# Loading the ramp of the mask centres ahead of the second image chunk, and moving a variance pass ahead of the distances

**Profiler page.** How to read it: one execution, slowest core, us unless ns; L and a number is a source line. 1 busy time by engine, 2 the same in 40 slices (tenths; PEclk the granted TensorE clock), 3 DMA queues, 4 the chain that set the end, 5 groups by cost and what they waited for, 6 DMA issues and landing times. The chain is left out here.

```text
span 799.1 us, 11619 instructions; the slowest of 8 cores (791.7 to 799.1 us)
## 1 busy us (share of the span) xinstructions
PE 731.3 (92%) x4268; PEld 501.9 (63%) x4268; DVE 706.7 (88%) x660; ACT 549.8 (69%) x1136; POOL 1.8 (0%) x5
## 2 busy tenths in 40 slices
PE   5999999999999999989899999999864689799999
PEld 4998865556675555766467655577521357457787
DVE  4664779999999999999999999999999999999633
ACT  5168976578786847777899836587685775577562
POOL 0000000000000000000000000000000000000000
PEclk8899999999999999999999999999797889999999
DMA  7800025323501561135123532611035205410001
GB/s 224 234 1 1 32 75 175 137 61 134 169 21 48 174 213 63 60 132 171 24 83 109 192 111 82 219 63 41 22 103 211 82 21 203 160 61 21 1 21 41
DMA packets 30484, 79.84 MB, mean 100 GB/s; under 512 B 7558, under 2 KB 13262, under 8 KB 30170
## 3 DMA queue, kind: packets, MB, share of 16 engines
q1 hardware_dynamic: 29676, 78.37, 30.1%
q10 hardware_dynamic: 752, 0.73, 0.3%
HBM read 42.84 MB, written 6.55 MB: 62 GB/s over the span
## 5 line engine op out<-in xcount | busy, mean ns | idle before, releaser
L1957 DVE TENSOR_TENSOR_SCAN hb<-da,hb 128x1570 f32<-128x1570 f32 (+1 forms) x80 | 271.9, 3420 | 1.0 <-ACT da L1589 0.6
L1025 PE MATMUL ps<-pad,conv_w 128*128 128x392 f32 x432 | 152.3, 496 | 0.0
L1091 PE MATMUL ps<-xt,up_k 123*121 123x256 f32 (+2 forms) x512 | 146.8, 419 | 4.1 <-ACT xt L1453 3.4
L1127 PEld LDWEIGHTS ps<-down_k,ys 121*128 121x128 f32 x1152 | 140.8, 192 | 11.7 <-issue 6.9
L1127 PE MATMUL ps<-down_k,ys 121*128 121x121 f32 (+2 forms) x1152 | 144.3, 275 | 0.0
L1978 DVE TENSOR_TENSOR hb<-hb,c_t 128x3136 f32<-128x3136 f32 (+1 forms) x47 | 140.5, 2997 | 0.1
L1463 ACT ACTIVATE ys<-ps 121x512 f32<-121x512 f32 x144 | 84.2, 593 | 65.0 <-PE ps L1091 59.7
L1025 PEld LDWEIGHTS ps<-pad,conv_w 128*128 128x128 f32 x432 | 80.5, 190 | 60.3 <-issue 7.9
L1589 ACT ACTIVATE da<-dx_t,a_neg 128x784 f32<-128x784 f32 x128 | 114.0, 940 | 5.5 <-DVE hb L1957 3.9
L1927 DVE TENSOR_TENSOR hb<-dx_t,b_t 128x3136 f32<-128x3136 f32 x32 | 109.2, 3416 | 2.5 <-PE ps L1232 1.5
L1091 PEld LDWEIGHTS ps<-xt,up_k 123*121 123x121 f32 x512 | 80.4, 185 | 35.5 <-ACT ys L1463 8.7
(11 more groups left out here) (246 smaller groups left out, 816.7 us busy)
## 6 DMA issues: line engine op xcount, KB each, us to landing
dx_t<-dx SPq DMA_DIRECT2D x32, 784.0 KB, 5.4
b_t<-scr SPq DMA_DIRECT2D x36, 392.0 KB, 4.5
c_t<-scr SPq DMA_DIRECT2D x36, 392.0 KB, 4.3
dx_t<-dx SPq DMA_DIRECT2D x14, 196.0 KB, 2.7
xa<-in_x SPq DMA_DIRECT2D x6, 392.0 KB, 4.5
xb<-xs SPq DMA_DIRECT2D x3, 784.0 KB, 6.3
out<-xb SPq DMA_DIRECT2D x6, 392.0 KB, 2.5
conv_w<-in_conv_w SPq DMA_DIRECT2D x2, 1152.0 KB, 8.5
```

The source lines that it names most:

```text
L1025: mm = nc.tensor.matmul(out, conv_w[:, c, tap, m * P:(m + 1) * P], pad[:, c, r0:r0 + HH // 2, tap % 3:tap % 3 + WW], start=False, stop=(i ...
L1091: mm = nc.tensor.matmul(out[0:KP, at:at + len(tiles) * P], up_k[1 - p][0:KP + 2, 4 * a + b, :], x16[0:KP + 2, pa[0]:pa[-1] + 1:2, pb[0]:pb ...
L1127: mm = nc.tensor.matmul(img(ps[:, reg, 0:17 * WW])[:, h + h0:h + h1, w + w0:w + w1], ys[0:KP, y % NY, at + n * P:at + (n + 1) * P], down_k ...
L1957: nc.vector.tensor_tensor_scan(h, a, b, 0.0, ALU.mult, ALU.add).then_inc(scan_done, 1)
```

**Timings so far.**

| what | value |
|---|---|
| time, median of 3 | 801.48 us |
| profiled execution | 801.03 us, span 799.1 us on the slowest core |
| spans of the 8 cores | 791.7 to 799.1 us |
| TensorE matmul busy | 731.3 us (92%) |
| VectorE busy | 706.7 us (88%) |
| ScalarE busy | 549.8 us (69%) |

**Computes.**

```python
def _get_mu(x):                      # x: the group-normed image
    sumX = jnp.maximum(x.sum((2, 3)), 1e-09)
    mu_x = jnp.maximum(jnp.round((ix * x).sum((2, 3)) / sumX), 1.0)   # ix = 1..28 over rows
    mu_y = jnp.maximum(jnp.round((iy * x).sum((2, 3)) / sumX), 1.0)   # iy = 1..28 over columns
...
    m = jnp.abs(posX - mu_x[:, :, None, None]) + jnp.abs(posY - mu_y[:, :, None, None])
    m = 1.0 - m * mask_weight.reshape(1, depth, 1, 1)
    m = jnp.maximum(m, -1.0)
    m = jnp.where(filt.reshape(1, depth, 1, 1) == 1.0, m, 1.0)
...
x = x + _L0_conv_ref(_gn(x), ...)    # mask, relu, conv 256 -> 256, bias
x = x + _L1_conv_ref(_gn(x), ...)    # upsample, clamp, downsample
x = x + _L2_conv_ref(_gn(x), ...)    # state-space scans
x = x + _L3_conv_ref(_gn(x), ...)    # upsample, clamp, downsample
```

**Change tried.** The ramp gets its own semaphore and is sent ahead of the second image chunk. The early constants shrink to filt, mask weight and grid, in that order, and the convolution's bias goes with the late loads, for which the first ScalarE eviction of the convolution (ws) now waits. VectorE's two products that fold filt into the mask weight become a step of their own (mw) after the first chunk's ramp sums and scaling. On ScalarE the second chunk's variance pass stands ahead of the first chunk's distances.

```diff
--- before.py
+++ after.py
@@ -229,7 +229,7 @@
 """
 
 ACT_ORDER = """
-gp.0.0@0 gq.0.0@0 gv.0.0@0 gp.0.1@0 ga.0.0@0 gn.0.0@0 gq.0.1@0 dist.0@0 gv.0.1@0 relu.0@0 ga.0.1@0 gn.0.1@0 dist.1@0
+gp.0.0@0 gq.0.0@0 gv.0.0@0 gp.0.1@0 ga.0.0@0 gn.0.0@0 gq.0.1@0 gv.0.1@0 dist.0@0 relu.0@0 ga.0.1@0 gn.0.1@0 dist.1@0
 relu.1@0 gp.0.1@1 ws.0@0 ws.1@0 gq.2.0@0 gv.2.0@0 ga.2.0@0 gq.0.1@1 gv.0.1@1 gn.2.0@0 gp.5.1@3 gp.5.0@3 gp.0.0@1
 tc.1.0.0@0 ws.2@0 tc.1.0.1@0 gp.4.0@2 lk.1.0.0@0 gp.4.1@2 ws.3@0 tc.1.0.2@0 tc.1.0.3@0 lk.1.0.1@0 lk.1.0.2@0
 lk.1.0.3@0 gq.2.1@0 gv.2.1@0 lk.1.0.4@0 ga.2.1@0 gq.4.0@2 gn.2.1@0 lk.1.0.5@0 lk.1.0.6@0 tc.1.1.0@0 tc.1.1.1@0
@@ -281,7 +281,7 @@
 
 
 DVE_ORDER = """
-mr.0.0@0 mr.1.0@0 mz.0@0 ms.0@0 mc.0@0 mb.0@0 md.0@0 mx.0@0 mr.0.1@0 wv.0@0 mr.1.1@0 ms.1@0 mz.1@0 mc.1@0 fold@0
+mr.0.0@0 mr.1.0@0 mz.0@0 mw@0 ms.0@0 mc.0@0 mb.0@0 md.0@0 mx.0@0 mr.0.1@0 wv.0@0 mr.1.1@0 ms.1@0 mz.1@0 mc.1@0 fold@0
 mb.1@0 md.1@0 mx.1@0 wv.1@0 ww.0@0 wu.0@0 wu.1@0 ww.1@0 wa.0@0 wb.0@0 wa.1@0 bias@0 wb.1@0 kron.0@0 wa.2@0 wb.2@0
 kron.1@0 wa.3@0 wb.3@0 cap.1.0.0@0 cap.1.0.1@0 kron.2@0 cap.1.0.2@0 cap.1.0.3@0 kron.3@0 cap.1.0.4@0 cap.1.0.5@0
 cap.1.0.6@0 cap.1.0.7@0 cap.1.0.8@0 fin.1.0.0@0 cap.1.1.0@0 fin.1.0.1@0 fin.1.0.2@0 cap.1.1.1@0 cap.1.1.2@0 mr.0.0@2
@@ -480,6 +480,7 @@
 
         s_means = sem("s_means")
         s_early = sem("s_early")
+        s_ramp = sem("s_ramp")
         s_conv = [sem(f"s_conv{c}") for c in range(NC)]
         s_load = sem("s_load")
         s_factors = sem("s_factors")
@@ -504,10 +505,7 @@
         raw_in = vb[:, 0:CH]
         raw_c1 = dx[:, 0:P]
         means = [(group_mean[:, :], t["group_mean"]), (ident[:, :], t["ident"])]
-        early = [
-            (ramp[:, :], t["ramp"]), (grid[:, :], t["grid"]),
-            (conv_b[:, :], t["conv_b"]), (neg_mw[:, :], t["mask_w"]), (filt[:, :], t["filt"]),
-        ]
+        early = [(filt[:, :], t["filt"]), (neg_mw[:, :], t["mask_w"]), (grid[:, :], t["grid"])]
         factors = [
             (raw_dt[:, 0:6 * P], t["dt_parts"]), (raw_in, t["in_x"]), (in_b[:, :], t["in_b"]), (raw_c1, t["c1_w"]), (c_b[:, :], t["c_b"]),
         ]
@@ -515,7 +513,7 @@
             (chan_mean[:, :], t["chan_mean"]), (chan_dev[:, :], t["chan_dev"]), (sel[:, :], t["sel"]),
             (in_w[:, :, P:2 * P], t["in_z"]),
             (c23_w[:, :, :, :], t["c23_w"]), (out_w[:, :], t["out_w"]), (out_b[:, :], t["out_b"]),
-            (bc_w[:, :, :], t["bc_w"]), (bc_low[:, :, :], t["bc_low"]), (dt_b[:, :], t["dt_b"]), (a_neg[:, :, :], t["al"]), (dvd[:, :, :], t["dvd"]),
+            (conv_b[:, :], t["conv_b"]), (bc_w[:, :, :], t["bc_w"]), (bc_low[:, :, :], t["bc_low"]), (dt_b[:, :], t["dt_b"]), (a_neg[:, :, :], t["al"]), (dvd[:, :, :], t["dvd"]),
             (ln_g[:, :], t["ln_g"]), (ln_b[:, :], t["ln_b"]),
             (up_k[0][KP:KP + 2, :, :], t["bias_on"][0]), (up_k[1][KP:KP + 2, :, :], t["bias_on"][1]),
             (xt[KP:KP + 2, :, :, :], t["bias_rows"]),
@@ -930,6 +928,7 @@
                 load(0, 0)
                 for dst, src in means:
                     sp.dma_start(dst, src).then_inc(s_means, 16)
+                sp.dma_start(ramp[:, :], t["ramp"]).then_inc(s_ramp, 16)
                 load(0, 1)
                 for dst, src in early:
                     sp.dma_start(dst, src).then_inc(s_early, 16)
@@ -1400,6 +1399,8 @@
 
                 def ws(s, g):
 
+                    if g == 0:
+                        act.wait_ge(s_load, 16 * len(loads))
                     act.wait_ge(conv_sum, g + 1)
                     if g >= 2:
                         act.wait_ge(wino_mixed, 2 * (g - 1))
@@ -1673,8 +1674,10 @@
                     nc.vector.memset(zero[:, :], 0.0).then_inc(s_set, 1)
                     nc.vector.memset(cst[:, 0:1], GN_EPS).then_inc(s_set, 1)
                     nc.vector.memset(cst[:, 1:2], LN_EPS).then_inc(s_set, 1)
+
+                def mw(s):
+
                     dve.wait_ge(s_early, 16 * len(early))
-
                     nc.vector.tensor_scalar(filt[:, :], filt[:, :], 1.0, -1.0, ALU.is_equal, ALU.mult).then_inc(s_set, 1)
                     dve.wait_ge(s_set, 4)
                     nc.vector.tensor_tensor(neg_mw[:, :], neg_mw[:, :], filt[:, :], ALU.mult).then_inc(s_set, 1)
@@ -1788,7 +1791,7 @@
                     if s == 0:
 
                         if c + a == 0:
-                            dve.wait_ge(s_early, 16 * len(early))
+                            dve.wait_ge(s_ramp, 16)
                         dve.wait_ge(gn_act[k][c], gn_at(k, s, 1))
                         image = img(x_of(s)[:, c, :])
                     else:
@@ -2040,7 +2043,7 @@
                     nc.vector.scalar_tensor_tensor(out=y1[:, :], in0=y1[:, :], scalar=bias_sum[:, 0:1], in1=z_of_sample(s),
                                                    op0=ALU.add, op1=ALU.mult).then_inc(gated, 1)
 
-                do = {"kron": kron, "fold": fold, "bias": bias, "md": md, "mr": mr, "mz": mz, "ms": ms, "mc": mc, "mb": mb, "mx": mx,
+                do = {"mw": mw, "kron": kron, "fold": fold, "bias": bias, "md": md, "mr": mr, "mz": mz, "ms": ms, "mc": mc, "mb": mb, "mx": mx,
                       "wu": wu, "wv": wv, "ww": ww, "wa": wa, "wb": wb, "x3": x3, "cap": cap, "fin": fin, "both": both, "sp4": sp4, "dl": dl, "db": db, "sc": sc, "hc": hc, "hca": hca,
                       "mix": mix, "gate": gate, "pregate": pregate, "close": close}
                 constants()
```

**Effect.** About level: a run takes 0.24% less time than it did.

The kernel takes 799.47 us (median of 20 runs, 797.47 at the lowest) against 801.49 us before, 20 runs as well. The ratio is 0.9976, 95% interval 0.9968 to 0.9985: some 2 us faster. Now and then an execution of any of these kernels runs some per cent longer on one half of the chip; the ratios, the mean spans and the times of the experiments leave those out. The profiled execution took 801.01 us, above that median, so the trace is read for its steps and not for its total.

A forecast was written before the change was run, and what follows sets the result against it. It took the start-up chain, the first 45 us, as the bound: 3.3 us gained if the clock falls, about 5.5 if it holds; leaning to holding, less a little for later waits, 4.2 us. Predicted 797.3 us, range 795.2 to 800.2.

The forecast's parts named there:

- VectorE's chain about 2.2 us forward, bounded by the normalized sum: Start-up on VectorE: with the ramp alone in front, the chunk's total starts about 2.2 us earlier, then waits for ScalarE.
- The variance matmul at about 10.9 us: Start-up on TensorE: second chunk's variance pass runs ahead of the distances from about 9.8, its matmul at about 10.9, before 14.72.
- The clock would hold once that idle stretch was gone: TensorE before the convolution: without its 3.46 us idle the clock doesn't fall; gain about 5.5 us, or 3.3 if it falls.
- The convolution's first 60 matmuls in about 10 us at full clock: Start of image 0's convolution on TensorE: first 60 records take about 10 us if the clock holds, instead of 12.72.
- The gain read from one core: Convolution start on the profiled core: from 20.00 to 16 to 17 us, giving 3.3 us even if the clock falls.
- Head start kept to the end, but for a little: From the convolution's start to the end: only a little head start is lost to later waits, leaving 4.2 us.
- The late loads don't hold ScalarE: ScalarE's first convolution eviction: late constants with conv_b should have landed at about 36 us; landing after 37 would give 803.5 us.

**Why the prediction was right in its direction and wrong in its size.**

The forecast was 797.3 us, 4.2 us faster; the kernel became 2.0 us faster (801.49 to 799.47 us, ratio 0.9976, interval 0.9968 to 0.9985). Main cause of the outcome: the two moves bring VectorE's first ramp sum forward from 8.8 to 6.5 us and TensorE's second variance matmul from 13.8 to 11.9 us (averages of the eight cores), and the end follows the start; but about half of that head start is lost in front of the convolution, where TensorE now waits for the last of the factor loads, so that the convolution starts only 1.1 us earlier, at 17.3 instead of 18.4. It then runs partly at half clock as before: its first 60 matmuls take 12.4 us on average in both kernels, so nothing is gained there.

- **VectorE's chain about 2.2 us forward, bounded by the normalized sum: right.** The total moved from 12.01 us on the core profiled before to 9.94 on the one after, with a wait of 0.93 us for ScalarE's normalized image just ahead of it.
- **The variance matmul at about 10.9 us: nearly.** It came at 11.7 on the slowest core and 11.9 on average; ScalarE's pass ran at 10.00 as forecast, and TensorE's filler in front of the matmul lasted until it.
- **The clock would hold once that idle stretch was gone: failed, and this is the step that the size hung on.** A new idle stretch took its place, for the last factor load: 0.3 to 3.3 us on the eight cores, 3.25 on the slowest. On it the granted clock read 1.00 at 14 to 16 us, 0.63 at 16 to 18 and 0.50 at 18 to 22.5. The forecast named the factor loads as what holds the start, and didn't draw from it that TensorE would idle again. Seven of the eight cores took 12.0 to 13.3 us for the convolution's first 60 matmuls, and only one 11.1, the time at full clock. With two more filler steps in the wait the clock stayed at 1.00 on seven of eight cores, the matmuls with folded weights began at 28.6 us instead of 29.6, and the ratio was 0.9969. With the factor loads sent ahead of the convolution weights and two filler steps between the factor matmuls and the convolution, all eight cores had the full clock there, and the kernel took 797.48 us, beside 800.05 us of the changed kernel and 800.97 us of the kernel before on the same chip. That is near the forecast time, but its gain, 2.9 us by the ratio of 0.9964, is still under the forecast 4.2, so the wait and the clock aren't the whole of the miss.
- **The convolution's first 60 matmuls in about 10 us at full clock: mis-sized.** With the factor loads ahead and two filler steps in front of the convolution they took 11.1 us on every core, and TensorE waited 0.4 to 0.6 us for VectorE's folded bias between them. The forecast had read 16 matmuls in a stretch of 2.5 us. Those of core 7 before reach over both edges of that stretch:

```profile
24.77 2.93 PE L1056 MATMUL ps<-dx_t,conv_w 128*128 128x196 f32 x16
```

That is 0.18 us for each, and 11.0 us for 60. Against the 12.72 us of that core a clock that holds was worth 1.7 us, and not 2.7.
- **The gain read from one core: mis-sized.** The core of the profile before was the latest of the eight, with its convolution at 20.0 us where the average was 18.4, and 3.3 us is what the forecast gave it even if the clock fell; the clock fell, and the kernel gained less than that. That very core did gain 3.3 us up to the first kernel product (44.36 to 41.09). But another core, core 5, was now the late one, at 43.75. Over the eight the product moved from 42.4 to 41.5 us in the first profile and to 41.4 in a second. The measured time and the mean span of the cores (796.4 to 794.6 us on one chip) moved by somewhat more, about 2 us. Why isn't shown; a profile is a single execution, its kernel product spreads by some 1.2 us from core to core, and the one before was early, with a mean span of 794.5 us.
- **Head start kept to the end, but for a little: right.** From VectorE's first kernel product, with which it builds the second layer's weights, to the last instruction 749 to 756 us pass on every core of every kernel tried. The two edits together, which moved the product 1.6 us forward, shortened the mean span by 1.8 us.
- **The late loads don't hold ScalarE: right for this change.** Its first convolution eviction came at 40.2 us on the slowest core, after TensorE, not after a load. The margin is small: with the filler in the wait a chunk of image 1 landed only at 38.3 us on one core, and ScalarE waited for it.

Of the two halves neither did it alone. With the variance pass moved and the ramp left, the ratio was 0.9992 (0.9982 to 1.0002); with the ramp sent ahead and the variance pass left, 0.9998 (0.9988 to 1.0007). Their shares in the mean span, 1.6 and 1.2 us, add up to more than the whole change's 1.9, so they seem to overlap, as they would where both run into the same loads; with errors of 0.3 to 0.5 us on each that isn't shown. Nor is it shown that the ramp adds to the variance pass: with that pass alone the kernel product came at 40.9 us on average, with the whole change at 41.5 and 41.4. With the changed kernel's factor loads ahead of the convolution weights and no filler the ratio was 0.9979 (0.9970 to 0.9988), no better than the change itself in time, though the average product came 1.2 us earlier: one core still ran its factor matmuls in 1.65 us instead of 0.93 and set the time.

The Trainium skill, page "DMA: Bandwidth & Descriptors", section "Queues, rings and completion order", says that each DMA engine works off the descriptors of one ring in their order. The runs agree: with c_b, the last factor load, behind 1152 KB of convolution weights the factor matmuls started at 14.9 us, and ahead of them at 13.6.

The Trainium skill, page "TensorE: Matmul & The Clock Gate", section "Part 1: The HAM clock gate", describes a gate that halves or restores the array's clock by how busy the array has been, and its section "Seeing it yourself" warns that the recorded events aren't fully reliable. The first is seen here at 0.50 after the wait for the load. The second is too: on three cores of the kernel before, the six factor matmul records took 1.65 us, as on cores at half clock, while the record reads 1.00 from 14 to 22 us.

**What to carry to other kernels.**

Before crediting an earlier start to an engine, ask what it will wait for next, and whether the clock falls with that wait as well: here mending both was worth another 0.2% (0.9984 to 0.9964), as much as the change itself. Read a start-up on all cores, since the core in the profile may be the latest of them, and another takes its place once it is helped. Take the length of a matmul from its own records and not from their number in a stretch, as records at the edges are counted in. When the slowest core is the maximum of eight scattered ones, the mean span shows a microsecond that the time alone leaves in its interval.

**What the runs showed that was not expected.**

- Two lengths of the rest. The same kernel on eight cores mostly takes 750 to 752 us or about 755 us after its first kernel product. Core 5's clock was 0.50 at 365 to 370 us though TensorE was busy for the whole 5.00 us of that stretch, and core 7, which came to the same matmuls 2.6 us earlier, stayed at 1.00. What makes it fall on one core and not on the other wasn't tried and stays open.
- Neither full busy records nor a record of 1.00 means full clock: with the factor loads first, core 5 was busy for all 2.00 us of 14 to 16 and 16 to 18 us, read 1.00, and did its factor matmuls at 1.65 us for six records, where cores of the same run needed 0.93.
